# Normalising and splitting inside the first attention's slots, and the value split in the second attention's first steps

## The chip, the cores and the metric

One core of one Trainium2 chip. The metric is the device time of one execution of the whole kernel in microseconds; before, three runs took 3099.67 to 3103.95 us, with a median of 3102.08.

## What is computed

Two decoder layers on x of 4 x 512 tokens with 512 features, in six sublayers, each followed by a residual and a normalisation. The change touches the first two sublayers and, through a shared function, the fourth:

```python
x = layernorm(x + causal_attention(x) @ W_out.T)       # 16 heads of 32
# cross attention: rows of x[b] and ctx[b] (token index!) are split into 8 heads of 64 rows
q = x.reshape(B, 8, 64, 512);  k = ctx.reshape(B, 8, 64, 512);  v = ctx likewise
x = layernorm(x + gamma * softmax(q.T k / 8) applied to v)
x = layernorm(x + bitnet_ffn(x))
x = layernorm(x + rope_attention(x))                   # 16 heads of 32, 180 of 512 keys kept
x = layernorm(x + expert_ffn(x)); x = layernorm(x + nvfp4_ffn(x))
# layernorm(x) = (x - mean) / sqrt(var + 1e-5), over the 512 features
```

## The kernel before

Everything that goes into TensorE is written as a sum of two float16 parts, hi = float16(a) and lo = float16(a - hi), and a product is three matmuls (hi.hi, hi.lo, lo.hi). `core.x` holds all 16 tiles of 128 tokens in float32. A sublayer is one or more blocks; in a block the five engines run their own programs, at its end they meet, and after a sublayer SyncE clears that sublayer's semaphores (`sublayer`, line 62).

`attention` (line 495) is shared by three sublayers. It runs over units of 8 heads (8 units in the first, 4 in the second, 8 in the third) in a pipeline of steps: in `step` s, unit s is prepared (projections, in the first and third attention), unit s - 1 gets its scores and their maxima, and unit s - 2 gets its exponentials and values. Each step has eight slots, one per head, in two halves of four; slots come in pairs (j = 0 and 1). In a slot TensorE writes score tiles (L552, with the mask L556) and scores for the maxima (L586, L590), between them a projection (L794), and the values of the head before (L572). ScalarE computes each exponential twice, as float32 `p_exp` and float16 `p_hi` (L650), two tiles before and two after its part of the projection (L942). VectorE takes maxima (L708), the low part `p_lo` = `p_exp` - `p_hi` for the whole head (L688, `split_lo`), the sum's reciprocal and the scaling of the output (L696, L700) and the projection's low part (L947). At the end of each half the maxima are transposed (L620), negated and split (L738, L741), and SyncE sends them as rows to the stacks (L781); it also stores the projections (L880) and loads them as stacks (L870, L871). After both units of a batch `output_projection` runs (L818 to L855) and adds to `core.x`. The first two pairs of slots of a step are written out; in the first and second attention the last two are a register loop (`unrolled=False`, `pairs`). GpSimd has nothing in the slots of the first and second attention; in the third it multiplies by the cosine (L1542) and takes a low part (L1548).

`Startup` (line 185) loads and splits weights and x for the first attention through six staging slots, some at step 0 and some in the middle of steps 0 to 3 and 5 (L219, L239, L244). Its first `2 * DC` = 8 pieces gate the first projection.

Between the first and the second attention five things follow one another, each in a block of its own: `layernorm` (statistics L354, their aggregation L357, root L374, reciprocal L359, scaling L362); `split_tiles` (line 958), which splits x and the context in pieces of 128 x 2048 (ScalarE L997, VectorE L1003) and stores both parts in DRAM from GpSimd's queue (L1012); a block of memsets (L1041 to L1049) and the load of gamma; `split_from_dram` for the values (L317, L323, L329); and the second attention, whose first act is to load its stacks from DRAM (L1071), as x and the context are needed there with 64 rows of a head on the partitions.

Of the kernel before, what the change touches and what calls it, by code (L numbers as in the profile page):

```python
# [184 lines left out]

class Startup:
# [4 lines left out]
    WIDTH, SLOTS = 512, 6  # L191
# [253 lines left out]
def no_extra(engine, step):  # L445

    pass


def attention(core, cfg, q_stacks, k_stacks, v_hi, v_lo, v_at, prepare, finish, scratch, mask=None, mask_t=None,  # L450
# [30 lines left out]
    scores_done, full_done, exp_done, p_done = (core.sem(n) for n in ("scores_done", "p_exp_done", "p_hi_done", "p_lo_done"))  # L481
# [57 lines left out]
    with nc.Block() as block:  # L539
        @block.tensor  # L540
        def _(pe):
# [98 lines left out]
        def _(act):  # L640
            act.sem_inc(exp_done, CREDIT_S)
            def exps(c, h, j, tiles):
                n = HU * c + h
                act.wait_ge(p_done, n + 1)
                act.wait_ge(pv_done, n + 1)
# [7 lines left out]
            def slot(step, i, j):  # L653
# [5 lines left out]
                if on(step - 2):  # L659
                    exps(step - 2, h, j, tile_halves[1])  # L660

            for step in range(U + 2):
                aside("scalar")(act, step)
                if not (on(step - 2) or preparing(step)):
                    continue
# [8 lines left out]
            finish["scalar"](act, U - 1)  # L674

        @block.vector
        def _(dve):
# [34 lines left out]
            def slot(step, i, j):  # L712
# [13 lines left out]
                if preparing(step) and "vector_late" in prepare:  # L726
                    prepare["vector_late"](dve, step, i, j)

# [31 lines left out]
            finish["vector"](dve, U - 1)  # L760

        @block.gpsimd
        def _(pool):
            pool.sem_inc(pv_done, CREDIT)
            for step in range(U + 2):
                aside("gpsimd")(pool, step)
                if preparing(step) and "gpsimd" in prepare:
                    pairs(pool, step, 0, lambda step, i, j: prepare["gpsimd"](pool, step, i, j))

        @block.sync  # L770
        def _(sp):
            for step in range(U + 2):
                aside("sync")(sp, step)
                m = step - 1
                for half in range(2):
# [7 lines left out]
                    if step < U:  # L783
                        prepare["sync"](sp, step, half)

# [101 lines left out]
def causal_attention(core, a, scratch_hi, scratch_lo):  # L887
# [4 lines left out]
    with ExitStack() as scope:  # L892
# [13 lines left out]
        startup = Startup(core, a, w, wo, Route(core, a, scope), masks, (v_hi, v_lo), k_stack, scope)  # L906
        part_done, stored = core.sem("part_done"), core.sem("part_stored")
# [6 lines left out]
        def tensor(pe, u, i, j, n, bank):  # L914
# [3 lines left out]
            if j == 1 and u == 0 and isinstance(i, int) and i == 0:  # L918
# [16 lines left out]
        def scalar(act, u, i, j, n, bank):  # L935
            whole, hi, _ = operands(u, i, j, bank)
            if j == 0 and u >= 1:
                act.wait_ge(stored, 128 * (u - 1) + (64 if isinstance(i, int) else 128))
# [10 lines left out]
        def sync(sp, u, half):  # L949
# [5 lines left out]
                  dict(per_head=True, loads=6, parts=8, unrolled=False, tensor=tensor, scalar=scalar, vector=vector, sync=sync),  # L955
                  output_projection(core, cfg, wo, ot, loaded=startup.x_loaded), scope, masks[0], masks[1], startup.hooks())


def split_tiles(core, name, pieces, width, shape=None, store=None):

    nc, slots = core.nc, 3
    with ExitStack() as scope:
        raw = [core.sbuf(scope, "raw", width, F32) for _ in range(slots)]
        parts = [[core.sbuf(scope, "part", width, F16) for _ in range(2)] for _ in range(2)] if store else None
        loaded = [core.sem("raw_loaded") for _ in range(slots)]
        hi_done, lo_done = core.sem("hi_done"), core.sem("lo_done")
        stored = core.parts_stored

        def source(i):
            return pieces[i][0] if pieces[i][0] is not None and pieces[i][3] else raw[i % slots][:]

        def view(ap):
            return shape(ap) if shape else ap

        def dest(i, part):
            return parts[part][i % 2][:] if store else pieces[i][1 + part]

# [1009 lines left out]
```

## Time and profile before

| | us |
|---|---|
| median of three runs | 3102.08 (3099.67 to 3103.95) |
| the profiled execution | 3098.8 |
| its span | 3097.0 |
| first attention, until its last addition | 0 to 517.8 |
| no matmul | 517.8 to 653.6 |
| second attention from its first matmul | 653.6 to about 890 |

The span is the time from the first to the last instruction of the profiled execution. Mean granted clock of TensorE over it: 0.847 of full speed. Busy time says how long an engine had an instruction under way, not that it ran at its peak, and a wait counts only where it stands on the chain that sets the end. Times in a timeline are microseconds from the span's start.

### The profile page before, as it was taken

How to read it: one execution, taken by the hardware profiler on the slowest of the kernel's cores; microseconds unless marked ns; L12 is line 12 of the kernel's file. 1: busy time of each engine (PE TensorE's matmuls, PEld its weight loads, DVE VectorE, ACT ScalarE, POOL GpSimd, SP SyncE). 2: the span in 40 equal slices, each digit the busy share in tenths (PEclk: the TensorE clock that was granted, in tenths of full speed). 3: DMA queues.
4: the chain of work that ended last, by engine and by line, in shares of the span. 5: the costliest groups of instructions: out<-in, count | busy, mean ns of one | idle time of the engine just before them, and what ended most of it. 6: DMA issues, size and time to landing. Idle time of an engine off the chain costs nothing. (4 is left out here: it accounts for less than half of the span.)

```text
span 3097.0 us, 45529 instructions
## 1 busy us (share of the span) xinstructions
PE 2283.6 (74%) x15813; PEld 1193.0 (39%) x15813; DVE 1688.6 (55%) x2900; ACT 936.9 (30%) x1757; POOL 256.7 (8%) x215
## 2 busy tenths in 40 slices
PE   4788885059832996367667377299999999999994
PEld 2455553015521443133334255144444444444442
DVE  4566675559857776455666433544435445444423
ACT  2345453126633554233435121111111111111110
POOL 2000000100000000021110211100101101100102
PEclk9899996559965998666676689599999999999997
DMA  4232110452112000211110210201010110100001
GB/s 119 79 93 66 52 35 1 163 134 65 22 78 86 0 0 1 71 58 36 40 32 25 109 55 1 104 19 41 0 41 0 41 41 0 41 0 0 0 0 54
DMA packets 103284, 139.44 MB, mean 45 GB/s; under 512 B 27248, under 2 KB 70384, under 8 KB 101104
## 3 DMA queue, kind: packets, MB, share of 16 engines
q1 hardware_dynamic: 97776, 120.89, 12.8%
q0 software_dynamic: 5376, 16.80, 1.5%
q8 instruction: 83, 1.36, 0.2%
q14 instruction: 49, 0.40, 0.0%
HBM read 106.46 MB, written 30.85 MB: 44 GB/s over the span
## 5 line engine op out<-in xcount | busy, mean ns | idle before, releaser
L794 PE MATMUL bank<-xt_hi,w 128*128 x2048 | 631.7, 385 | 96.2 <-POOL w L1886 96.2
L1813 DVE SCALAR_TENSOR_TENSOR inner<-bank,gelu 128x512 f32<-128x512 f32 x128 | 88.5, 691 | 594.6 <-PE bank L794 594.6
L794 PE MATMUL bank<-xt_lo,w 128*128 x1024 | 394.7, 385 | 0.0
L1750 PE MATMUL bank<-w,inner_part 128*128 128x512 f16 x1536 | 342.0, 379 | 0.0
L650 ACT ACTIVATE p_exp<-bank 128x512 f32<-128x512 f32 (+4 forms) x512 | 271.2, 530 | 226.0 <-PE bank L552 116.4
L794 PEld LDWEIGHTS bank<-xt_hi,w 128*128 128x128 f16 x2048 | 203.1, 99 | 348.7 <-issue 114.4
L708 DVE TENSOR_REDUCE top<-bank 128x2 f32<-128x360 f32 (+8 forms) x512 | 263.6, 544 | 107.3 <-PE bank L586 99.3
L688 DVE TENSOR_TENSOR p_lo<-p_exp,p_hi 128x1280 f16<-128x1280 f32 (+2 forms) x160 | 249.6, 1560 | 79.5 <-ACT p_hi L650 45.5
L1780 ACT ACTIVATE gelu<-bank 128x512 f32<-128x512 f32 x128 | 76.4, 597 | 691.6 <-PE bank L794 691.5
L650 ACT ACTIVATE p_hi<-bank 128x512 f16<-128x512 f32 (+4 forms) x512 | 273.8, 535 | 0.0
L1750 PEld LDWEIGHTS bank<-w,inner_part 128*128 128x128 f16 x1536 | 150.3, 98 | 181.2
L1886 POOL TENSOR_TENSOR w<-code,s_lo 128x768 f16 x64 | 114.6, 1811 | 900.9 <-DVE w L1857 900.9
L586 PE MATMUL bank<-k_stack,q_stack 96*128 96x180 f16 (+5 forms) x512 | 126.7, 308 | 79.7 <-DVEq L744 38.1
L552 PE MATMUL bank<-q_stack,k_stack 98*128 (+5 forms) x384 | 137.6, 392 | 44.8 <-ACT p_hi L650 33.2
L586 PE MATMUL bank<-xt_lo,xt_hi 128*128 128x512 f16 (+1 forms) x128 | 56.7, 443 | 146.8 <-DMA k_b<-ctx_parts_lo 136.5
L794 PEld LDWEIGHTS bank<-xt_lo,w 128*128 128x128 f16 x1024 | 101.4, 99 | 123.5 <-issue 6.4
L572 PE MATMUL bank<-v_hi,p_hi 90*128 90x33 f16 (+2 forms) x1152 | 109.1, 183 | 27.1 <-DVE p_lo L688 26.5
L572 PEld LDWEIGHTS bank<-v_hi,p_hi 128*128 128x128 f16 (+1 forms) x1152 | 96.3, 99 | 53.6 <-DVE p_lo L688 43.9
L586 PEld LDWEIGHTS bank<-k_stack,q_stack 96*128 96x128 f16 (+1 forms) x512 | 53.1, 110 | 141.8 <-DVE top L708 44.4
L572 PE MATMUL bank<-v_hi,p_lo 90*128 90x33 f16 (+2 forms) x1152 | 106.2, 182 | 0.0
L572 PE MATMUL bank<-v_lo,p_hi 90*128 90x33 f16 (+2 forms) x1152 | 106.1, 182 | 0.0
L1542 POOL TENSOR_TENSOR by_cos<-flat,cos 128x512 f32<-128x512 f32 (+1 forms) x32 | 29.5, 920 | 884.6 <-ACT flat L1504 884.6
(219 smaller groups left out, 3937.3 us busy)
## 6 DMA issues: line engine op xcount, KB each, us to landing
q_stack<-qk_parts_hi SPq DMA_DIRECT2D x64, 128.0 KB, 2.3
raw<-in_ctx_t SPq DMA_DIRECT2D x8, 1024.0 KB, 6.0
qk_parts_hi<-qk_part SPq DMA_DIRECT2D x48, 128.0 KB, 2.0
qk_parts_lo<-qk_part SPq DMA_DIRECT2D x48, 128.0 KB, 1.9
raw<-in_x_t SPq DMA_DIRECT2D x16, 256.0 KB, 4.6
k_stack<-qk_parts_hi SPq DMA_DIRECT2D x32, 128.0 KB, 2.9
q_stack<-qk_parts_lo SPq DMA_DIRECT2D x32, 128.0 KB, 2.7
x<-in_x SPq DMA_DIRECT2D x4, 1024.0 KB, 7.5
```

The lines of the kernel that those rows point to most:

```text
L552: last = nc.tensor.matmul(bank[0:kn, 0:BANK - q0], ks[b][0:r, ds(h * keys + k0, kn)], qs[b][0:r, ds(h * BANK + q0, BANK - q0)], start=(n = ...
L572: last = nc.tensor.matmul(out, pp[j][0:kn, at:at + P], vv[0:kn, ds(col, dv1)], start=(t == tiles[0] and m == 0), stop=(t == tiles[-1] and ...
L586: last = nc.tensor.matmul(bank[:, i * keys:i * keys + w], qs[b][0:rows, ds(h * BANK + qt * P, P)], ks[b][0:rows, ds(h * keys, w)], start=( ...
L650: nc.scalar.activation(dst[0:kn, cfg.offset[t]:cfg.offset[t] + w], s_banks[t % n_s][0:kn, 0:w], ACT.Exp, scale=cfg.scale).then_inc(done, 1)
L688: nc.vector.tensor_tensor(p_lo[j][0:kmax, :], p_exp[j][0:kmax, :], p_hi[j][0:kmax, :], ALU.subtract).then_inc(p_done, 1)
L708: nc.vector.tensor_reduce(top[u % 2][:, ds(h * TB + qts[0], k)], ring[g % 2][:, 0:k * w].rearrange("p (q k) -> p q k", q=k), AX.X, ALU.max ...
L794: last = nc.tensor.matmul(out, lhs(a, c), rhs(b, c), start=(c == 0 and n == 0), stop=(c == chunks - 1 and n == 2 and not more))
L1542: nc.gpsimd.tensor_tensor(by_cos[k][:, 0:width(i)], flat[k][:, 0:width(i)], table(cos, i), ALU.mult).then_inc(cos_done, 1)
L1750: last = nc.tensor.matmul(core.psum[4 + t][:], part[p][n][:, t * P:(t + 1) * P], w[j][n % 2][q][:, (4 + n // 2) * GROUP:(5 + n // 2) * GROUP],
L1780: nc.scalar.activation(gelu[n % 2][:], core.psum[2 * (n % 2)][:], ACT.Gelu_apprx_tanh, scale=1 / W_SCALE).then_inc(gelu_done, 1)
L1813: nc.vector.scalar_tensor_tensor(inner[n % 2][:], core.psum[2 * (n % 2) + 1][:], H_SCALE / W_SCALE, gelu[n % 2][:], ALU.mult, ALU.mult).th ...
L1886: nc.gpsimd.tensor_tensor(w[j][e][1][:, at], values(e), s_lo[:], ALU.mult).then_inc(w_lo_done, 1)
```

## The change

- A class `RowNorm` does the normalisation per tile of 128 tokens: statistics of four tiles in slots 0 to 3 of steps 5, 7 and 9, the root on ScalarE at the end of slot 3, scaling in slots 4 to 7.
- A class `Handover` casts each scaled tile to its high part on ScalarE one slot later and subtracts on GpSimd another slot later, into `xt_hi`/`xt_lo`; SyncE stores a batch at steps 7 and 9. In the 16 slots of steps 6 and 7 it splits one tile of the context per slot: load and two stores from ScalarE's queue, copy and subtraction on GpSimd. The last four tiles of x follow after the attention's end (`*_end`), in the same block. It stages through `Startup`'s slots, which are four now.
- The separate `layernorm` and `split_tiles` are gone for this place.
- `attention`: every engine gets a hook at the end of each slot and of the block; in all three attentions the first 512 columns of `p_lo` are computed by GpSimd, as soon as the first tile of the head is there, the rest by VectorE; values and exponentials wait for both.
- The first attention is written out (`unrolled=True`).
- Second attention: memsets, value split and gamma are moved into its steps 0 and 1: values in 16 pieces of 128 x 512 through six slots, loads and casts by ScalarE, subtraction by GpSimd; TensorE waits for them at step 2. Only the values' columns of ones and zeros are set, by GpSimd; four memsets for the stacks' extra rows stay on VectorE, in step 0.

```diff
+class RowNorm:
+    def take_stats(self, dve, t):
+        nc.vector.bn_stats(stats, self.row(t)).then_inc(self.stats_done, 1)
+        if b:
+            dve.wait_ge(self.std_done, b)
+        dve.wait_ge(self.stats_done, t + 1)
+        nc.vector.bn_aggr(self.mean_var[:, 2 * k:2 * k + 2], stats).then_inc(self.mean_done, 1)
+    def take_root(self, act, b):
+        act.wait_ge(self.mean_done, TB * (b + 1))
+        if b:
+            act.wait_ge(self.rstd_done, b)
+        self.core.nc.scalar.activation(self.std[:], self.mean_var[:].rearrange("p (t k) -> p t k", k=2)[:, :, 1], ACT.Sqrt,
+                                       bias=self.core.eps[:, 0:1]).then_inc(self.std_done, 1)
...
+class Handover:
+    FIRST = 6
...
+    def due(self, step, h, late):
+        b, k = divmod(Attention.HU * (step - 5) + h - late, 2 * Attention.HU)
+        return TB * b + k if 0 <= b < NB - 1 and k < TB else None
...
+    def scalar(self, act, step, i, j):
...
+        if t is not None:
+            self.x_hi(act, t)
+        if counted is not None and counted % TB == TB - 1:
+            self.norm.take_root(act, counted // TB)
+        if 0 <= k + 3 < NT:
+            n = k + 3
+            if n < Startup.SLOTS:
+                act.wait_ge(self.startup.lo_done, len(self.startup.pieces))
+            else:
+                act.wait_ge(self.c_lo_done, n - Startup.SLOTS + 1)
+            act.dma_start(self.raw(n)[:], self.ctx[n * P:(n + 1) * P, :]).then_inc(self.c_loaded[n % Startup.SLOTS], 16)
+        if 0 <= k - 2 < NT:
+            n = k - 2
+            act.wait_ge(self.c_lo_done, n + 1)
+            for dram, part in zip(self.ctx_parts, self.c_part[n % 2]):
+                act.dma_start(dram[n * P:(n + 1) * P, :], part[:]).then_inc(self.c_stored[n % 2], 16)
+    def gpsimd(self, pool, step, i, j):
...
+            pool.wait_ge(self.c_loaded[k % Startup.SLOTS], 16 * (k // Startup.SLOTS + 1))
+            if k >= 2:
+                pool.wait_ge(self.c_stored[k % 2], 32 * (k // 2))
+            nc.gpsimd.tensor_copy(hi[:], self.raw(k)[:]).then_inc(self.c_hi_done, 1)
+            pool.wait_ge(self.c_hi_done, k + 1)
+            nc.gpsimd.tensor_tensor(lo[:], self.raw(k)[:], hi[:], ALU.subtract).then_inc(self.c_lo_done, 1)
...
+    def vector_end(self, dve):
+        for t in range(3 * TB, NT):
+            self.norm.take_stats(dve, t)
+        for t in range(3 * TB, NT):
+            self.norm.scale_row(dve, t)
+    def sync_end(self, sp):
+        self.store(sp, 2)
+        self.store(sp, 3)
+        sp.wait_ge(self.x_stored, 32 * NB)
...
-    WIDTH, SLOTS = 512, 6
+    WIDTH, SLOTS = 512, 4
...
             def values(u, h, j):
                 pe.wait_ge(p_done, n + 1 + CREDIT)
+                pe.wait_ge(first_done, n + 1 + CREDIT)
...
             def exps(c, h, j, tiles):
                 act.wait_ge(p_done, n + 1)
+                act.wait_ge(first_done, n + 1)
...
             def split_lo(n, j):
-                nc.vector.tensor_tensor(p_lo[j][0:kmax, :], p_exp[j][0:kmax, :], p_hi[j][0:kmax, :], ALU.subtract
+                nc.vector.tensor_tensor(p_lo[j][0:kmax, BANK:], p_exp[j][0:kmax, BANK:], p_hi[j][0:kmax, BANK:], ALU.subtract
...
         def _(pool):
+            def slot(step, i, j):
+                if on(step - 2):
+                    n = HU * (step - 2) + 2 * i + j
+                    pool.wait_ge(exp_done, KT * n + 1 + CREDIT_S)
+                    pool.wait_ge(pv_done, n + 1)
+                    nc.gpsimd.tensor_tensor(p_lo[j][0:kmax, 0:BANK], p_exp[j][0:kmax, 0:BANK], p_hi[j][0:kmax, 0:BANK],
+                                            ALU.subtract).then_inc(first_done, 1)
+                if preparing(step) and "gpsimd" in prepare:
+                    prepare["gpsimd"](pool, step, i, j)
+                aside("gpsimd_slot")(pool, step, i, j)
...
-                  dict(per_head=True, loads=6, parts=8, unrolled=False, tensor=tensor, scalar=scalar, vector=vector, sync=sync),
+                  dict(per_head=True, loads=6, parts=8, unrolled=True, tensor=tensor, scalar=scalar, vector=vector, sync=sync),
...
+        def scalar_begin(act, step):
+            if step > 0:
+                return
+            for i in range(RAW):
+                load_piece(act, i)
+            for i, (_, hi, _) in enumerate(pieces):
+                act.wait_ge(raw_loaded[i % RAW], 16 * (i // RAW + 1))
+                nc.scalar.copy(hi, source(i)).then_inc(v_hi_done, 1)
+                if 1 <= i <= len(pieces) - RAW:
+                    act.wait_ge(v_lo_done, i)
+                    load_piece(act, i + RAW - 1)
...
+        def tensor_begin(pe, step):
+            if step == 1:
+                pe.wait_ge(rows_set, 2)
+            if step == 2:
+                pe.wait_ge(rows_set, 4)
+                pe.wait_ge(ones_set, 2 * DC)
+                pe.wait_ge(v_lo_done, len(pieces))
...
-                core.sublayer(lambda: layernorm(core, out=out if n == last - 1 else None, **norm))
+                if norm:
+                    core.sublayer(lambda: layernorm(core, out=out if n == last - 1 else None, **norm))
```

## Rows read from the trace of the kernel before

**Rows 1.** The page's first part: busy time of each engine, share, instructions.

```profile
PE 2283.6 (74%) x15813; PEld 1193.0 (39%) x15813; DVE 1688.6 (55%) x2900; ACT 936.9 (30%) x1757; POOL 256.7 (8%) x215
```

**Rows 2.** Stretches: length, busy PE, PEld, DVE, ACT, POOL, clock, DMA share, GB/s.

```profile
133.00:500.00 367.00, 309.28 (x3427) 192.55 (x3425) 246.03 (x494) 197.09 (x544) 0.00 (x0) 0.93 0.20 56
517.83:653.59 135.76, 0.00 (x0) 0.00 (x1) 70.24 (x70) 24.28 (x14) 12.05 (x16) 0.51 0.42 138
694.25:836.00 141.75, 128.25 (x1471) 75.39 (x1470) 128.48 (x179) 92.86 (x184) 0.00 (x0) 1.00 0.24 51
1350.00:1710.00 360.00, 253.94 (x2391) 144.38 (x2389) 225.29 (x471) 160.41 (x319) 43.67 (x51) 0.68 0.11 33
```

**Rows 3.** Timeline of all engines, 517 to 654 us: start, duration, instruction [idle before].

```profile
517.14 0.69 DVE L855 TENSOR_TENSOR x<-bank,x 128x512 f32<-128x512 f32 x1 [1.90 <-PE bank L794]
...
521.11 9.59 DVE L354 BATCH_NORM_STATS2 stats<-x 128x6 f32<-128x512 f32 x16 [3.27 <-PEq L70]
530.62 1.15 DVE L357 BATCH_NORM_AGGREGATE mean_var<-stats 128x2 f32<-128x6 f32 x16
...
532.43 7.38 DVE L362 TENSOR_SCALAR x<-x,mean_var,rstd 128x512 f32<-128x512 f32 x16
...
607.60 3.47 DVE L1045 MEMSET k_b<- 3x4096 f16 x1 [0.91 <-issue]
...
643.44 0.66 SPq L1071 DMA_DIRECT2D xt_hi<-x_parts_hi  x1
...
653.59 0.61 PE L586 MATMUL bank<-xt_lo,xt_hi 128*128 128x512 f16 x1 [136.49 <-DMA k_b<-ctx_parts_lo]
```

**Rows 4.** Timeline lines of GpSimd, VectorE (third attention) and ScalarE (second attention).

```profile
1311.12 1.26 POOL L1542 TENSOR_TENSOR by_cos<-flat,cos 128x512 f32<-128x512 f32 x1 [723.79 <-ACT flat L1504]
1314.39 1.15 POOL L1548 TENSOR_TENSOR qk_part<-rotated,qk_part 128x512 f16<-128x512 f32 x1 [2.00 <-ACT qk_part L1510]
...
1311.87 1.06 DVE L1533 TENSOR_TENSOR by_sin<-swapped,sin 128x512 f32<-128x512 f32 x1
1509.90 0.69 DVE L1533 TENSOR_TENSOR by_sin<-swapped,sin 128x512 f32<-128x512 f32 x1
...
688.61 1.28 ACT L650 ACT_TABLE_LOAD   x1 [47.96 <-PE bank L552]
689.91 0.60 ACT L650 ACTIVATE p_exp<-bank 128x512 f32<-128x512 f32 x1
```

**Rows 5.** DMA issues with KB and median us to landing; then one of the timeline.

```profile
qk_parts_hi<-qk_part SPq DMA_DIRECT2D x48, 128.0 KB, 2.0
ctx_parts_lo<-part POOLq DMA_DIRECT2D x4, 512.0 KB, 5.3
...
42.45 0.95 SPq L880 DMA_DIRECT2D qk_parts_lo<-qk_part  x2
```

**Rows 6.** A stretch of the second attention's step 1 (the clock is third from the end).

```profile
656.00:668.00 12.00, 12.00 (x28) 1.69 (x26) 9.10 (x14) 0.00 (x0) 0.00 (x0) 0.50 0.30 57
```

**Rows 7.** Stretches of one pair of slots, first attention: written out, then looped twice.

```profile
388.59:398.02 9.43, 9.10 (x116) 6.16 (x114) 7.76 (x17) 6.47 (x18) 0.00 (x0) 1.00 0.01 2
303.94:314.91 10.97, 9.90 (x124) 6.42 (x121) 7.95 (x17) 6.47 (x18) 0.00 (x0) 1.00 0.00 0
410.29:421.59 11.30, 9.98 (x124) 6.41 (x121) 8.00 (x17) 6.47 (x18) 0.00 (x0) 1.00 0.01 2
```

**Rows 8.** Timeline of ScalarE in the written pair.

```profile
388.93 0.60 ACT L650 ACTIVATE p_exp<-bank 128x512 f32<-128x512 f32 x1 [0.92 <-PE bank L556]
...
392.00 0.58 ACT L942 CAST qk_part<-bank 128x512 f16<-128x512 f32 x1 [1.22 <-PE bank L794]
```

**Rows 9.** Low part in each attention, ns min/median/max; waits of the third, total, times, longest.

```profile
L688 DVE TENSOR_TENSOR p_lo<-p_exp,p_hi x64: 1478/1480/1493, 113.0 to 498.5; 128x1280 f16<-128x1280 f32 x64
...
L688 DVE TENSOR_TENSOR p_lo<-p_exp,p_hi x32: 2279/2291/2293, 694.3 to 880.3; 128x2048 f16<-128x2048 f32 x32
...
L688 DVE TENSOR_TENSOR p_lo<-p_exp,p_hi x64: 1210/1222/1437, 1360.7 to 1707.8; 90x1024 f16<-90x1024 f32 x64
...
PE bank L572 <- DVE p_lo L688: 24.9, 36, 1.1
```

**Rows 10.** Timeline, TensorE's first projection.

```profile
23.14 0.61 PE L794 MATMUL bank<-xt_hi,wqkv 128*128 128x512 f16 x1 [6.44 <-DVE wqkv L244]
```

More of the change, by code:

```diff
@@ L442, in __init__, with no_extra @@
         self.max_groups = [(0, 1), (2, 3)] if 2 * keys <= BANK else [(0,), (1,), (2,), (3,)]
-def no_extra(engine, step):
+def no_extra(*_):
     pass
@@ L660, in slot @@
                     exps(step - 2, h, j, tile_halves[1])
+                aside("scalar_slot")(act, step, i, j)
             for step in range(U + 2):
                 aside("scalar")(act, step)
[L664 to L665 removed]
                 for j in range(2):
@@ L764, in _ @@
             pool.sem_inc(pv_done, CREDIT)
+            pool.sem_inc(first_done, CREDIT)
+            kmax = max(cfg.key_tiles)
+            def slot(step, i, j):
[8 more added lines that the diff above has]
+                aside("gpsimd_slot")(pool, step, i, j)
             for step in range(U + 2):
                 aside("gpsimd")(pool, step)
-                if preparing(step) and "gpsimd" in prepare:
-                    pairs(pool, step, 0, lambda step, i, j: prepare["gpsimd"](pool, step, i, j))
+                pairs(pool, step, 0, slot)
+            aside("gpsimd_end")(pool)
         @block.sync
@@ L1056, in cross_attention @@
-        heads = lambda t: t[:].rearrange("p (h e) -> p h e", e=DH)
-        value = lambda part, c: v[part][:, c * VT:(c + 1) * VT].rearrange("p (h e) -> p h e", e=DH + 1)[:, :, 0:DH]
-        split_from_dram(core, [(ctx_t[c * P:(c + 1) * P, :], value(0, c), value(1, c)) for c in range(DC)], DH)
+        value = lambda part, c: v[part][:, c * VT:(c + 1) * VT].rearrange("p (h e) -> p h e", e=DH + 1)
+        RAW, PIECE = 6, 8
+        raw = [sb("raw", PIECE * DH, F32) for _ in range(RAW)]
+        pieces = [(ctx_t[c * P:(c + 1) * P, n * PIECE * DH:(n + 1) * PIECE * DH],
+                   *(value(part, c)[:, n * PIECE:(n + 1) * PIECE, 0:DH] for part in range(2)))
+                  for n in range(NB) for c in range(DC)]
@@ new lines, in cross_attention, with load_piece @@
+        raw_loaded = [core.sem("raw_loaded") for _ in range(RAW)]
+        v_hi_done, v_lo_done, rows_set, ones_set, gamma_loaded = (
+            core.sem(n) for n in ("v_hi_done", "v_lo_done", "rows_set", "ones_set", "gamma_loaded"))
+        source = lambda i: raw[i % RAW][:].rearrange("p (h e) -> p h e", e=DH)
+        def load_piece(act, i):
+            act.dma_start(raw[i % RAW][:], pieces[i][0]).then_inc(raw_loaded[i % RAW], 16)
+        def scalar_begin(act, step):
[9 more added lines that the diff above has]
+                    load_piece(act, i + RAW - 1)
@@ new lines, in gpsimd_begin, with vector_begin @@
+        def gpsimd_begin(pool, step):
+            if step > 0:
+                return
+            for c in range(DC):
+                for part, fill in enumerate((1.0, 0.0)):
+                    nc.gpsimd.memset(value(part, c)[:, :, DH:DH + 1], fill).then_inc(ones_set, 1)
+            for i, (_, hi, lo) in enumerate(pieces):
+                pool.wait_ge(v_hi_done, i + 1)
+                nc.gpsimd.tensor_tensor(lo, source(i), hi, ALU.subtract).then_inc(v_lo_done, 1)
+        def vector_begin(dve, step):
+            if step == 0:
+                for n in range(2):
+                    nc.vector.memset(k_b[n][DH:DH + 3, :], 1.0).then_inc(rows_set, 1)
+                    nc.vector.memset(q_b[n][DH:DH + 1, :], 0.0).then_inc(rows_set, 1)
+            if step == 3:
+                dve.wait_ge(gamma_loaded, 16)
```

176 lines of the change are left out of this document (99 added, 77 removed).

## Prediction

> **What bounds the kernel now.** I read the page first: TensorE is busy for 74% of the span, VectorE 55%, GpSimd 8% [rows 1]. These are averages over six sublayers, so the next view is busy time by stretch [rows 2]. The reader is to see four stretches that the change touches. In the first attention's middle (133 to 500 us) TensorE is busy for 309 of 367 us and GpSimd not at all. Between the first attention's last addition and the second attention's first matmul (517.83 to 653.59 us) TensorE does nothing for 135.76 us. In the second attention's full steps (694 to 836 us) VectorE is busy for 128.5 of 141.8 us. In the third attention (1350 to 1710 us) no engine is full: 254 and 225 of 360 us. Then the timeline of the idle stretch [rows 3]: layernorm from 521.11, scaling until 532.43 + 7.38 = 539.8; then, block after block, the split of x and context through DRAM, memsets (one of them at 607.60) and the value split; stack loads from 643.44 to the first matmul at 653.59. It is a serial chain of short blocks, and all of it is waited for.
>
> **The change, part by part.**
>
> *The stretch between the attentions.* Three quarters of the layernorm, 12 of 16 tiles of the split of x, and all of the context split go into slots of the first attention. The memsets and the value split go beside steps 0 and 1 of the second. What stays serial after 517.83:
> (a) statistics of four tiles: 9.59/16 = 0.60 and 1.15/16 = 0.07 each [rows 3]. Here each is followed by waits on its own result, for which I allow 0.28, an estimate: 0.95 x 4 = 3.8.
> (b) root and reciprocal: 531.77 to 532.43 = 0.66 [rows 3], plus 1.28 for a table load [rows 4], which may now follow the wait: 1.9. (In layernorm only 0.66 parts the two, so there it lay under the statistics.)
> (c) the last four tiles: one scale 0.46, one cast 0.6, then GpSimd's four subtractions, one after the other, at 1.15 (a 128x512 f16<-f32 subtraction on GpSimd [rows 4]), handoffs 0.2: 5.9.
> (d) two stores of 512 KB for the last batch, then the wait: issue 1.0 and about 4.7 to land (5.3 for the same size from GpSimd's queue [rows 5]): 5.7.
> (e) block end and semaphore clearing: 521.11 - 517.83 = 3.3 before; the sublayer has some 15 semaphores more: 4.3.
> (f) stack loads to first matmul: 10.15 before [rows 3], plus 0.5 for the start and 3 because ScalarE's queue sends 1.5 MB of values at the same moment: 13.6. VectorE's four memsets of this step are two of 3.47 as at 607.60 [rows 3] and two of half the length, with gaps of 0.4 to 0.9: 12.0, so they end at about the same time and VectorE's first maxima wait for neither much longer.
> Sum 3.8 + 1.9 + 5.9 + 5.7 + 4.3 + 13.6 = 35.2, so 135.8 - 35.2 = **100.6 us saved**; with loads at 10 to 17 and stores at 4 to 8 it is 94 to 106. The value split itself, 16 pieces at 1.15 on GpSimd = 18.4 plus about 6 until the first piece is there, has until step 2, which begins 35 us after the first matmul (the first exponential is at 689.91 [rows 4]); its cover is step 1. If that were gone it would cost 25. The granted clock doesn't help: its mean over the 135.76 us is 0.51 [rows 2], so it fell to half within some 4 us of the pause, and it is still half at 656 to 668 with TensorE busy throughout [rows 6]. A pause of 35 us is long against that, so step 1 stays at the lower of the two levels (1.2 GHz).
>
> *Loop to straight code in the first attention.* Slots come in pairs. A straight pair (388.59 to 398.02) takes 9.43 us, the same pair from the loop 10.97 and 11.30, with the same VectorE and ScalarE work [rows 7]. Per step two pairs leave the loop: about 1.6 for the second, and half of that for the first, which holds the end of a half. So 2.4 to 3 per step over steps 1 to 5 and 1.5 in step 8: **-16** (bounds -22 and 0, if the pairs differ for another reason). Steps 6 and 7 are priced below.
>
> *The context split (steps 6 and 7).* Each of 16 slots gets one load and two stores on ScalarE's queue and two operations on GpSimd. An issue took 0.95/2 us on SyncE's queue [rows 5], so 1.4 per slot. In a straight pair ScalarE is busy for 6.47 of 9.43 us [rows 7], idle for 3.0, of it 0.92 ahead of a head and 1.22 ahead of the projection's cast [rows 8], and 2.8 goes in: covered on paper, but it stands behind a head's exponentials, ahead of the next. There is a ring, too: GpSimd's piece k waits for the store of piece k-2, which ScalarE issues at the end of slot k; that lands after 2.0 [rows 5]; then two operations at 1.15 (the copy has no row; between 0.5 and 1.15, I take 1.15 as the nearest), and ScalarE's next load waits for them: 1.4 + 2.0 + 2.3 + 0.3 = 6.0 per slot against 5.65 now (half of 11.30, a pair of step 7 [rows 7]). So steps 6 and 7 gain nothing from straight code and lose: **+8** (0 to +24).
>
> *Roots in slots.* Steps 5, 7 and 9 each hold a square root. ScalarE waits there for VectorE's statistics, which stand behind the subtraction of the same head (0.94 + 0.95 + waits = 2.1), then two table loads of 1.28 [rows 4] and 0.3: 5.0. Its idle time, some 1.2 at this place and 1.2 while the projection runs [rows 8], covers part: 2.6, 2.6, and 3.8 in step 9, where nothing is projected. **+8** (+3 to +16). Twelve casts of 0.6 on ScalarE, statistics and scales (12 x 0.95 and 12 x 0.5) on VectorE: VectorE has more freed than that; ScalarE +1.5 in step 9. By the Trainium skill (ScalarE: Activation LUTs, "What ACT_TABLE_LOAD costs") a switch also has a drain of 1380 ns ahead of the load; by that the six switches would cost 8 more. Here the activation follows its load within 0.02 us [rows 4]; what stands before the load this row can't show.
>
> *The low part's first bank on GpSimd.* This is in all three attentions. VectorE takes 1.48, 2.29 and 1.22 us for 1280, 2048 and 1024 columns [rows 9]: 1.05 ns a column, so 512 fewer free 0.54. GpSimd needs 1.15, and may begin with the head's first tile. First attention: TensorE-bound, 64 slots, TensorE's waits for maxima there are small: **-4** (-8 to 0). Second: 24 slots in which VectorE is nearly without a gap, 128.5/24 = 5.35 us of work each; but TensorE is busy for as long [rows 2], so the next limit is near: I take 0.4 of the 0.54, 22 times: **-9** (-13 to 0). Third: no engine is full [rows 2], and TensorE waits for the low part itself, 24.9 us in 36 waits [rows 9]; there GpSimd starts only one tile, 1.0 us, ahead, and ends at about VectorE's own start + 0.3. I take 0.2 x 64 = **-12** (-25 to +8). New waits: TensorE's values, and ScalarE's exponentials two heads on, wait for both halves; behind GpSimd's wait stand its rotary products of the same slot, which VectorE needs only a slot later.
>
> *Start.* Four staging slots for six: the first projection at 23.14 had waited 6.44 us for the eighth piece's low part [rows 10], behind VectorE's memsets. The fifth and sixth load now leave only after VectorE's first subtractions, and not before the memsets: **+1** (0 to +4). Collisions on GpSimd and VectorE in steps 6 and 7: **+2** (0 to +8).
>
> Sum: -100.6 - 16 + 8 + 8 + 1.5 - 4 - 9 - 12 + 1 + 2 = **-121**. The profiled execution took 3098.8 (span 3097.0), 3.3 below the median of 3102.1, within the runs' spread; 3102 - 121 = 2981.
>
> **Rivals.**
> *Given back in the slots* (about 3030). The gap closes (-100) but the pairs gain nothing, the ring costs 1.5 a slot (+24), roots are exposed whole (+15), GpSimd's halves move nothing: -100 + 24 + 15 + 3 = -58 to -75. For it: ScalarE gets work between heads where TensorE waits for its result. Against: 3 us of its idle time per pair, and a straight pair that was seen at 9.43.
> *More from the halves* (about 2950). VectorE's 0.54 counts in nearly every slot (-8, -13, -24), roots +5, ring +3: about -150. For it: VectorE's load in the second attention. Against: TensorE's is as large.
> *GpSimd holds VectorE up: slower.* In the third attention's start a 128x512 product on VectorE took 1.06 us with GpSimd's running since 1311.12 until 1312.38, and 0.69 alone [rows 4]: it ended 0.55 after GpSimd's. VectorE's low part in the third attention ranges from 1210 to 1437 ns, in the others it doesn't vary, and there GpSimd is idle [rows 9]. VectorE's subtraction, with two inputs from SBUF like this one, would wait up to 1.15 in each of 160 slots: +184, with no gain from the halves (-96 for the rest): 3102 - 96 + 184 = 3190. It turns slower from 96/160 = 0.6 us lost per slot. Against: GpSimd's half can begin after the first of four tiles, some 2 us ahead of VectorE's; only in the third attention (two tiles) do they meet. The Trainium skill (SBUF — State Buffer, "SBUF: two separate sides") states the rule behind this: the port pair is an exclusive lock, the first to start holds it for its whole instruction, and the other is blocked. By that rule, the trace agrees in this row.
> *The moved work isn't hidden, the gap stays.* The tail needs over 60 us, because stores or memsets are slow: 3015 to 3030. The rows give no reason.
>
> **How the numbers follow.** Forecast's own case (2955 to 3012) 0.66; given back 0.13; more from the halves 0.14; gap half closed 0.04; GpSimd holds VectorE up 0.03, of which 0.02 end slower. The range 2942 to 3022 leaves out the slow rival, most of the half-closed gap and part of each neighbour. A measurement can tell 0.2%, 6 us, from no change. Faster 0.97, same 0.01, slower 0.02.
>
> **What would show it.** Right: the first matmul of the second attention about 35 us after the last addition of the first (wrong if over 45); pairs of some 9.5 in steps 2 to 5; some 6 us a slot in steps 6 and 7 with ScalarE waiting for the context's low part; a hole of 4 to 5 us on ScalarE around each root; periods near 5.0 in the second attention; VectorE's subtraction at 0.94, 1.75 and 0.68 us, and not longer. Wrong: subtraction durations that spread upwards; GpSimd ending after VectorE with TensorE waiting for it; slots of 6 us in steps 2 to 5.

## The result and the profile after

The changed kernel takes 2987.6 us (median of four runs, 2982.8 to 2994.5) against 3103.0 for the kernel before, run beside it: a ratio of 0.9635, 95% interval 0.9622 to 0.9648, or 115 us less. The forecast was 2981. The profiled execution is the longest of its four (2994.45, span 2992.6), so its rows show 104 us less; the same kernel was profiled once more later (span 2989.4).

The page's first part after, against [rows 1]: GpSimd has doubled, VectorE lost 96 us of work, TensorE is busy for 76% of a shorter span.

```profile
PE 2268.2 (76%) x15813; PEld 1193.0 (40%) x15813; DVE 1592.6 (53%) x2887; ACT 940.5 (31%) x1786; POOL 505.4 (17%) x431
```

Stretches after, in the columns of [rows 2] (length, busy time of PE, PEld, DVE, ACT and POOL, granted clock, DMA share, GB/s): the first attention's middle, the idle stretch from last addition to first matmul, the second attention's full steps, the third attention.

```profile
131.00:487.00 356.00, 294.50 (x3342) 191.27 (x3340) 232.54 (x526) 200.89 (x538) 108.52 (x97) 0.92 0.30 87
522.67:561.45 38.78, 0.00 (x1) 0.04 (x2) 16.56 (x18) 7.54 (x13) 14.30 (x20) 0.55 0.61 143
602.00:743.50 141.50, 132.81 (x1517) 78.69 (x1516) 121.02 (x182) 93.84 (x187) 27.13 (x23) 0.98 0.24 52
1256.00:1616.00 360.00, 255.13 (x2433) 146.52 (x2431) 216.37 (x483) 162.44 (x323) 116.71 (x115) 0.72 0.12 34
```

The second row answers to the 135.76 us of before: 38.78, so 97.0 of the time went there. The timeline of that stretch, shortened:

```profile
521.98 0.69 DVE L1040 TENSOR_TENSOR x<-bank,x 128x512 f32<-128x512 f32 x1 [1.90 <-PE bank L979]
...
526.09 0.18 DVE L208 BATCH_NORM_AGGREGATE norm_mean_var<-norm_stats 128x2 f32<-128x6 f32 x1
526.31 0.30 ACT L214 ACTIVATE norm_std<-norm_mean_var,eps 128x4 f32<-128x4 f32 x1 [15.21 <-DVE norm_mean_var L208]
526.64 0.18 DVE L219 RECIPROCAL norm_rstd<-norm_std 128x4 f32<-128x4 f32 x1 [0.36 <-ACT norm_std L214]
...
528.12 4.70 POOL L272 TENSOR_TENSOR xt_lo<-x,xt_hi 128x512 f16<-128x512 f32 x4 [17.10 <-ACT xt_hi L268]
...
532.86 0.36 SPq L314 DMA_DIRECT2D x_parts_hi<-xt_hi  x1
533.26 0.51 SPq L314 DMA_DIRECT2D x_parts_lo<-xt_lo  x1
541.29 0.66 SPq L1226 DMA_DIRECT2D xt_hi<-x_parts_hi  x1
541.35 3.92 ACTq L1171 DMA_DIRECT2D raw<-in_ctx_t  x6
...
548.36 5.57 SPq L1226 DMA_DIRECT2D xt_lo<-ctx_parts_hi  x2
...
555.75 3.10 SPq L1226 DMA_DIRECT2D k_b<-ctx_parts_lo  x1
```

Read it by the prediction's letters: (a) statistics end 3.6 us after the addition (3.8 forecast); (b) root and reciprocal need 0.6 (1.9), since the table load ran ahead of ScalarE's wait (it started at 509.81); (c) scale, cast and GpSimd's four subtractions end at 532.82, 6.0 later (5.9); (d) and (e) the stores and the block's end take until 541.29, 8.5 (10.0); (f) the stack loads up to the first matmul at 561.45 take 20.2 (13.6): SyncE's issues, 0.6 each at first, stretch to 2.8 and 3.1. The value split had cover enough: its last subtraction ends at 574.9, and the first low part of step 2 starts at 599.1.

Where the rest went is read from one landmark: SyncE's first transfer of the negative maxima's high part, which ends each half of a step. Distances in us between such transfers, and to the ends of the span:

| stretch | before | changed | changed, again | before, written out | low part whole | six slots | four pairs |
|---|---|---|---|---|---|---|---|
| start to step 1's first half | 81.9 | 88.3 | 88.3 | 81.3 | 88.4 | 76.9 | 91.8 |
| to the end of step 5 | 235.0 | 222.0 | 219.0 | 224.0 | 228.3 | 217.6 | 218.9 |
| steps 6 and 7 | 106.7 | 117.1 | 115.1 | 98.6 | 117.1 | 101.7 | 103.1 |
| step 8 | 47.5 | 44.0 | 44.7 | 45.8 | 49.2 | 44.7 | 43.8 |
| to the second attention's first half | 199.0 | 106.6 | 106.9 | 201.4 | 105.3 | 105.8 | 104.4 |
| second attention, to step 4's end | 168.7 | 165.6 | 165.7 | 168.7 | 174.5 | 163.3 | 163.5 |
| to the third attention's first half | 501.1 | 502.2 | 498.4 | 498.0 | 500.6 | 498.6 | 498.6 |
| third attention, to step 8's end | 349.8 | 340.7 | 341.6 | 349.0 | 349.9 | 341.4 | 341.6 |
| to the end | 1407.3 | 1406.2 | 1409.6 | 1407.4 | 1410.6 | 1407.2 | 1406.1 |

The changed kernel lost 6.3 us at the start and 10.4 in steps 6 and 7, and gained 13.0, 3.6, 92.4, 3.1 and 9.1 in the other rows of the attentions. So the gap carries nearly everything, and within the first attention gain and loss cancel: step 8 ends at 471.32 for 471.13, and the last addition, after step 9 with its root, 4.8 later than before (522.67 for 517.83). Two executions of one kernel differ in these rows too, by up to 3.8 us (columns "changed" and "changed, again").

### The profile page after: what moved, and what is told of

The parts are those of the page before. It is cut to its first block and busy times, and to the rows that moved or that the text cites. A ratio compares the mean times of both kernels' runs of the same rounds, so it can differ in the third digit from the quotient of the medians.

```text
span 2992.6 us, 44439 instructions
## 1 busy us (share of the span) xinstructions
PE 2268.2 (76%) x15813; PEld 1193.0 (40%) x15813; DVE 1592.6 (53%) x2887; ACT 940.5 (31%) x1786; POOL 505.4 (17%) x431
## 5 line engine op out<-in xcount | busy, mean ns | idle before, releaser
L876 DVE TENSOR_REDUCE top<-bank 128x1 f32<-128x512 f32 (+5 forms) x512 | 262.9, 543 | 103.4 <-PE bank L753 96.1
L943 POOL TENSOR_TENSOR p_lo<-p_exp,p_hi 128x512 f16<-128x512 f32 (+1 forms) x160 | 189.5, 1184 | 588.0 <-ACT p_hi L818 516.2
L856 DVE TENSOR_TENSOR p_lo<-p_exp,p_hi 128x768 f16<-128x768 f32 (+2 forms) x160 | 172.6, 1079 | 93.1 <-ACT p_hi L818 59.1
L753 PE MATMUL bank<-k_stack,q_stack 96*128 96x180 f16 (+4 forms) x512 | 122.7, 305 | 74.6 <-DVE top L876 38.6
L718 PE MATMUL bank<-q_stack,k_stack 98*90 98x512 f16 (+4 forms) x384 | 136.6, 389 | 54.8 <-ACT p_hi L818 47.3
L739 PE MATMUL bank<-v_hi,p_hi 128*128 128x33 f16 (+1 forms) x1152 | 105.2, 183 | 13.5 <-DVE p_lo L856 12.6
L739 PE MATMUL bank<-v_hi,p_lo 128*128 128x33 f16 (+1 forms) x1152 | 103.7, 181 | 0.0
L739 PE MATMUL bank<-v_lo,p_hi 128*128 128x33 f16 (+1 forms) x1152 | 103.6, 181 | 0.0
L753 PEld LDWEIGHTS bank<-k_stack,q_stack 96*128 96x128 f16 x512 | 52.8, 110 | 127.5 <-DVE top L876 58.0
```

The lines of the kernel that those rows point to most:

```text
L718: last = nc.tensor.matmul(bank[0:kn, 0:BANK - q0], ks[b][0:r, ds(h * keys + k0, kn)], qs[b][0:r, ds(h * BANK + q0, BANK - q0)], start=(n = ...
L739: last = nc.tensor.matmul(out, pp[j][0:kn, at:at + P], vv[0:kn, ds(col, dv1)], start=(t == tiles[0] and m == 0), stop=(t == tiles[-1] and ...
L753: last = nc.tensor.matmul(bank[:, i * keys:i * keys + w], qs[b][0:rows, ds(h * BANK + qt * P, P)], ks[b][0:rows, ds(h * keys, w)], start=( ...
L856: nc.vector.tensor_tensor(p_lo[j][0:kmax, BANK:], p_exp[j][0:kmax, BANK:], p_hi[j][0:kmax, BANK:], ALU.subtract).then_inc(p_done, 1)
L876: nc.vector.tensor_reduce(top[u % 2][:, ds(h * TB + qts[0], k)], ring[g % 2][:, 0:k * w].rearrange("p (q k) -> p q k", q=k), AX.X, ALU.max ...
L943: nc.gpsimd.tensor_tensor(p_lo[j][0:kmax, 0:BANK], p_exp[j][0:kmax, 0:BANK], p_hi[j][0:kmax, 0:BANK], ALU.subtract).then_inc(first_done, 1)
```

## Experiments

Ratios are to the kernel before, in the same series; the changed kernel's is 0.9635. A difference to the changed kernel in us is that of the ratios by 3101.

**1. The kernel before, written out.** The first attention's slots are straight code, the rest as before.

```diff
-  act.wait_ge(stored, 128 * (u - 1) + (64 if isinstance(i, int) else 128))
+  act.wait_ge(stored, 128 * (u - 1) + 64 * (i // 2 + 1))
-  dict(per_head=True, loads=6, parts=8, unrolled=False, ...
+  dict(per_head=True, loads=6, parts=8, unrolled=True, ...
```

> The kernel before, with the first attention's slots written out in place of the loop over the second to fourth pair; nothing else is changed. My theory (the -16 of the prediction): the two loop pairs per half cost 1.6 and 0.8 us more than straight ones, so steps 1 to 8 shrink by 2.4 to 3 each and the whole by about 16 us; intervals between low parts in the former loop pairs fall from 11.0 and 11.3 per pair to 9.4. Rival: the loop pairs are longer for another reason (the end of the half, DMA waits), and it gives 0 to 5.

Measured: 0.9944 (0.9924 to 0.9963), -17 us; the profiled span is 22.9 shorter, 21.5 of it by the end of the first attention. My theory holds. Steps 6 and 7 take 98.6 us for 106.7: that gain the changed kernel gives away.

**2. The low part whole on VectorE again** (changed kernel; the GpSimd operation and the waits for it go).

```diff
-  nc.vector.tensor_tensor(p_lo[j][0:kmax, BANK:], p_exp[j][0:kmax, BANK:], ...
+  nc.vector.tensor_tensor(p_lo[j][0:kmax, :], p_exp[j][0:kmax, :], ...
-  nc.gpsimd.tensor_tensor(p_lo[j][0:kmax, 0:BANK], ... ).then_inc(first_done, 1)
```

> The changed kernel with the low part of p whole on VectorE again, in all three attentions (no GpSimd operation, no wait for it). By what the two traces show, the GpSimd half is worth 11 us in the third attention, about 2.5 in the second and 0 to 4 in the first: 13 to 18 us slower than the changed kernel. The prediction had 4 + 9 + 12 = 25. Rival: the halves collide on GpSimd and VectorE and cost what they give, within 5 us of the changed kernel.

Measured: 0.9754 (0.9724 to 0.9784), 37 us slower than the changed kernel, its profiled span 31.0: twice what I expected. By the table: 11.5 in the first attention up to step 8's end, 8.9 in the second, 9.2 in the third. TensorE's waits say what the half does. In the same 360 us of the third attention it waited for VectorE's low part like this, with the half on GpSimd and without (us, times, longest; first the changed kernel):

```profile
PE bank L739 <- DVE p_lo L856: 10.7, 25, 1.1
```

```profile
PE bank L738 <- DVE p_lo L854: 24.4, 36, 1.1
```

**3. Six staging slots** for four. They are also the buffers of the context's loads.

```diff
-    WIDTH, SLOTS = 512, 4
+    WIDTH, SLOTS = 512, 6
```

> The changed kernel with six staging slots for the start, as before, in place of four. My theory: the first half's end (the first store of the negative maxima's high part), at 88.25 in the changed kernel and 81.94 before, comes back to about 82, so 6 us from the ring of four; little of it is lost later, total -5. The prediction had +1 for it. Rival: the start is later because of the added work on other queues, and the landmark stays within 1 us of 88.

Measured: 0.9559 (0.9533 to 0.9585), -24 us, five times what I expected. The first landmark is at 76.9 (11.4 earlier), and steps 6 and 7 take 101.7 us: ScalarE's load of piece k+3, which leaves in slot k, waits with four staging slots for GpSimd's piece k-1, of the slot before, and with six for piece k-3.

**4. Four pairs of context tiles** for two, slots left at four.

```diff
-  self.c_part = [[... for _ in range(2)] for _ in range(2)]
+  self.c_part = [[... for _ in range(2)] for _ in range(4)]
...
-            if k >= 2:
-                pool.wait_ge(self.c_stored[k % 2], 32 * (k // 2))
+            if k >= 4:
+                pool.wait_ge(self.c_stored[k % 4], 32 * (k // 4))
...
```

> The changed kernel with four pairs of context tiles in place of two, so GpSimd's piece k waits for the store of piece k-4. My theory: steps 6 and 7 took 117.1 us against 106.7 before because the ring turns once per two slots with stores landing in 3 to 5 us; with four they fall to 100 to 107, total -10 to -15. Rival: it is ScalarE's issues and GpSimd's operations themselves, and steps 6 and 7 stay above 113.

Measured: 0.9565 (0.9548 to 0.9583), -22 us; steps 6 and 7 take 103.1. So either cut opens the ring, which runs through both: the store of piece k-2, GpSimd's piece k, ScalarE's next load (k+4), and behind it in ScalarE's order the store of piece k-1, for which GpSimd's piece k+1 waits. The ring, in the changed kernel's timeline of step 7, GpSimd and then ScalarE:

```profile
384.14 0.61 POOL L307 CAST ctx_part<-raw 128x512 f16<-128x512 f32 x1 [7.30 <-DMA ctx_parts_lo<-ctx_part]
384.83 1.15 POOL L309 TENSOR_TENSOR ctx_part<-raw,ctx_part 128x512 f16<-128x512 f32 x1
385.94 1.15 POOL L943 TENSOR_TENSOR p_lo<-p_exp,p_hi 128x512 f16<-128x512 f32 x1
389.73 0.61 POOL L307 CAST ctx_part<-raw 128x512 f16<-128x512 f32 x1 [2.64 <-DMA ctx_parts_lo<-ctx_part]
...
386.01 0.34 ACTq L291 DMA_DIRECT2D raw<-in_ctx  x1
386.39 0.45 ACTq L296 DMA_DIRECT2D ctx_parts_hi<-ctx_part  x1
386.87 0.45 ACTq L296 DMA_DIRECT2D ctx_parts_lo<-ctx_part  x1
387.50 0.60 ACT L818 ACTIVATE p_exp<-bank 128x512 f32<-128x512 f32 x1 [5.10 <-POOL p_lo L943]
```

A store lands late (issued at 378.15, 5.9 us before GpSimd's copy starts), GpSimd waits 7.30 with the next head's low part behind it, ScalarE's load waits for GpSimd, and the exponentials behind ScalarE's issues wait 5.10. TensorE has a projection to work on until 386.8 and then waits 1.84 for ScalarE; over steps 6 and 7 such waits make 5.6 us, and none without the split (experiment 5). How long the 16 stores of the low parts take (us to landing, minimum, median, maximum):

```profile
DMA to landing us min/median/max: 1.8/2.8/5.9
```

**5. Without the context's split.** No loads, no ScalarE stores and no GpSimd operations of it; the context's parts are filled with x's low part, so that part of the computation is left out.

```diff
-        if 0 <= k + 3 < NT:
+        if False:
-        if 0 <= k - 2 < NT:
+        if False:
...
-        if 0 <= k < NT:
+        if False:
...
+        if step == 8:
...
```

> The changed kernel without the context's split: no loads, no stores on ScalarE's queue and no GpSimd operations of it in steps 6 and 7 (the context's parts are filled with x's low part by eight transfers of SyncE in step 8, so the second attention works on other numbers). My theory: from the end of step 6's first half to that of step 8's first half the changed kernel needs 111.4 us, with four pairs of tiles 96.1, the kernel before written out 92.5; without the split 90 to 93. So the operations themselves cost some 5 and the ring of two 15. Rival: the four pairs already hide all of it, and it gives 96.

Measured: 0.9579 (0.9555 to 0.9603), -17 us. Steps 6 and 7, one row each for the changed kernel, the one without the split, and six slots:

```profile
310.22:427.34 117.12, 97.19 (x996) 60.57 (x996) 72.04 (x157) 59.38 (x158) 55.26 (x51) 0.88 0.40 116
```

```profile
305.22:403.36 98.14, 86.66 (x996) 56.83 (x996) 67.51 (x157) 58.76 (x157) 23.28 (x20) 1.00 0.23 66
```

```profile
294.50:396.23 101.73, 86.82 (x996) 56.70 (x996) 71.92 (x157) 59.48 (x158) 55.65 (x51) 1.00 0.47 133
```

GpSimd's 32 us and ScalarE's issues cost 3.6 us when the ring is open (101.7 - 98.1) and 19.0 when it is closed (17.0 in the changed kernel's second execution). Of the 19, 10.5 are TensorE's own busy time (97.2 for 86.7) with the same 996 matmuls: with its pauses in the ring the granted clock is 0.88 over the stretch (0.91 in the second execution), where the other two show 1.00.

**6. The values' loads after the stack loads.**

```diff
+            for half in range(2):
+                act.wait_ge(core.prepared[0][half], 96)
             for i in range(RAW):
                 load_piece(act, i)
```

> The changed kernel in which ScalarE sends the loads of the second attention's values only when all stack loads of step 0 have landed. My theory: the stack loads need 20.2 us to the first matmul because 1.5 MB of values go at the same moment; without them 13.6, as in the prediction, so the first end of a half in the second attention comes 6 us earlier after the gap. The value split then ends later but still ahead of step 2. Total -4 to -6. Rival: the stack loads are slow by themselves (SyncE issues them in 5.6 us for two), nothing changes, or step 2 waits for the values and it is slower.

Measured: 0.9594 (0.9564 to 0.9623), -13 us. The stack loads' first and last issue, then the first matmul:

```profile
530.77 0.66 SPq L1228 DMA_DIRECT2D xt_hi<-x_parts_hi  x1
...
538.42 0.61 SPq L1228 DMA_DIRECT2D k_b<-ctx_parts_lo  x1
```

```profile
541.43 0.58 PE L753 MATMUL bank<-xt_lo,xt_hi 128*128 128x512 f16 x1 [30.04 <-DMA k_b<-ctx_parts_lo]
```

20.2 us became 10.7, the issues stay at 0.6, and from the last addition's end (512.12) to the first matmul it is 29.3 us for 38.8. That is 9.5 of the 13 us; the rest is not located. The Trainium skill (DMA: Bandwidth & Descriptors, "Issuing engines are not separate DMA queues") states that transfers interleave on the same 16 engines whichever engine issued them; the rows agree. VectorE is next: its memsets end at 544.07, and its first maximum starts at 544.11.

**7. Without the roots' tables** (another function in place of the square root, so x is scaled by another number).

```diff
-  ... self.mean_var[:]...[:, :, 1], ACT.Sqrt,
+  ... self.mean_var[:]...[:, :, 1], ACT.Identity,
```

> The changed kernel with a function that needs no other table in place of the square root, in all four places (x is scaled by another number): neither of the two table loads around each is left. The prediction had 2.6, 2.6 and 3.8 us for those in the slots and 1.9 in the tail. By the two traces I expect 2.7 less in step 9, 2 to 3 in steps 5 and 7 each, nothing in the tail: -7 to -9. Rival: in steps 5 and 7 ScalarE's idle time covers it, -3.

Measured: 0.9628 (0.9605 to 0.9651), -2 us, not told apart from the changed kernel's. Steps 6 and 7 take 112.1 (115.1 and 117.1), step 5 48.7 (49.7 and 49.9). The rival is nearer. Step 9's root in the changed kernel:

```profile
484.07 1.28 ACT L214 ACT_TABLE_LOAD   x1
486.02 0.30 ACT L214 ACTIVATE norm_std<-norm_mean_var,eps 128x4 f32<-128x4 f32 x1 [0.67 <-DVE norm_mean_var L208]
486.33 1.28 ACT L818 ACT_TABLE_LOAD   x1
487.63 0.60 ACT L818 ACTIVATE p_exp<-bank 128x512 f32<-128x512 f32 x1
```

The first load lies within the wait for VectorE's statistics, only the second is bare.

**8. The second attention written out** (its `unrolled=False` made True).

> The changed kernel with the second attention's slots written out too. If the loop costs there what it cost in the first (1.6 and 0.8 per pair and half), its four full steps shrink by 5 to 8 us, of which the last half ends at 743.5 now. Rival: TensorE is full there (132.8 of 141.5 us), so 0 to 3.

Measured: 0.9593 (0.9568 to 0.9619), -13 us. The second attention takes 160.9 up to step 4's end (165.6 and 165.7; without any change to it the other kernels' executions show 162.8 to 163.5), the stretch behind it 495.2 for 498.4 to 502.7. So 2 to 5 there and at least 3 behind; the rest of the 13 is not located.

**9. Six slots at the start only**, the context's loads kept to four.

```diff
-        return self.startup.raw[k % Startup.SLOTS]
+        return self.startup.raw[k % 4]
-                act.wait_ge(self.c_lo_done, n - Startup.SLOTS + 1)
+                act.wait_ge(self.c_lo_done, n - 4 + 1)
...
-    WIDTH, SLOTS = 512, 4
+    WIDTH, SLOTS = 512, 6
```

> Six staging slots for the start, but the context's loads still use four. It parts the two effects of six slots. My theory: the start alone gives 5 to 11 us (the first end of a half at 77 to 83 for 86 to 92), and the stretch from step 6's first half to step 8's stays at 109 to 111 us, since load k+3 still waits for piece k. Total -6 to -11. Rival: the ring is in the stores only, and the slots bring it down to 97 here too.

Measured: 0.9594 (0.9572 to 0.9616), -12 us beside the changed kernel of the same series (0.9633). First landmark at 78.2, steps 6 and 7 at 114.6: the start is worth 10 us, the ring is separate, and the rival falls. SyncE's weight loads and TensorE's first projection, first with four slots:

```profile
18.26 8.79 SPq L384 DMA_DIRECT2D raw<-in_l_qkv_t  x8
...
26.75 0.61 PE L979 MATMUL bank<-xt_hi,wqkv 128*128 128x512 f16 x1 [10.06 <-DVE wqkv L409]
```

```profile
4.81 16.79 SPq L384 DMA_DIRECT2D raw<-in_l_qkv_t  x8
```

```profile
22.98 0.61 PE L979 MATMUL bank<-xt_hi,wqkv 128*128 128x512 f16 x1 [6.29 <-DVE wqkv L409]
```

With four, no weight piece leaves before VectorE's first subtraction at 17.56, behind its memsets.

**10. The changed kernel again.**

> The changed kernel once more, beside the two others: its first four runs spread over 12 us and its profiled one was the longest. If the spread is in how TensorE's clock is granted, other steps at a lower clock will show, and the median lies between 2982 and 2990.

Measured: 0.9633 (0.9605 to 0.9661), median 2986.6, 2981.6 to 2997.1. It confirms the first figure.

**11. Together:** six slots, three pairs of context tiles, late values, the second attention written out.

> The changed kernel with six staging slots for four, three pairs of context tiles for two, the values' loads behind the stack loads, and the second attention written out. Singly, against the changed kernel's median of 2987.6, six slots gave -26 (start and ring), four pairs -22 (ring only, the same 15 us in steps 6 and 7), late values -13 (7 to 9 of it in the gap) and the written-out second attention -12. If ring, start, gap and second attention are separate: -11 - 15 - 8 - 5 = -39, so 2949, range 2940 to 2956. Rival: the changed kernel's four runs were high ones and part of every single gain is that, and the sum is nearer to 2955.

Measured: 0.9496 (0.9473 to 0.9518), median 2949.6 (2935.9 to 2949.8): 43 us below the changed kernel by the ratios, 37 by the medians of this series, and 5.0% below the kernel before. The median is the 2949 that was expected; the parts are less so. In the profiled execution the first landmark is at 80.9, where six slots alone had 76.9 and 78.2, and steps 6 and 7 took 106.7, not 102 (at a clock of 0.97 and 0.93), while the second attention up to step 4's end took 157.6 and the stretch behind it 491.4.

## Why the prediction was right, and where it was not

**Right.** The gap: (a) to (e) sum to 18.6 measured for 21.6 forecast, and the whole to 38.8 for 35.2, so 97.0 saved for 100.6; it was under the bound of 45.

Loop to straight code: -16 forecast for steps 1 to 5 and 8, -12.7 measured alone (experiment 1), and as forecast nothing of it is left in steps 6 and 7, where it would have been another 8.1.

Steps 6 and 7: the text gave them no gain from straight code and +8 for the context, with one root (2.6) and the collisions (2) on top, 12.6 in all; they took 8.4 and 10.4 more than before, and the ring that the text described is the cause (experiments 3 to 5). Against the kernel without the split a slot is 1.2 us longer (19.0/16); the forecast's 6.0 stood 1.3 above half a straight pair. That the terms fit so well is partly luck: GpSimd's copy takes 0.61, not 1.15, and a store lands after 2.8 and up to 5.9, not 2.0.

Third attention: -12 forecast, -9.1 and -8.2 measured. VectorE's low part took what was worked out in the first two attentions (0.94 and 1.75 forecast), but not in the third (0.68 forecast). GpSimd's in all three, then VectorE's in each:

```profile
L943 POOL TENSOR_TENSOR p_lo<-p_exp,p_hi x160: 1148/1155/1962, 112.8 to 1602.3; 128x512 f16<-128x512 f32 x96, 90x512 f16<-90x512 f32 x64
...
L856 DVE TENSOR_TENSOR p_lo<-p_exp,p_hi x64: 945/948/1841, 117.2 to 501.4; 128x768 f16<-128x768 f32 x64
...
L856 DVE TENSOR_TENSOR p_lo<-p_exp,p_hi x32: 1748/1758/1759, 602.8 to 786.7; 128x1536 f16<-128x1536 f32 x32
...
L856 DVE TENSOR_TENSOR p_lo<-p_exp,p_hi x64: 686/774/953, 1266.6 to 1603.3; 90x512 f16<-90x512 f32 x64
```

In the third attention the median is 774 ns against a minimum of 686, a mild form of the spread that the prediction named as a sign of being wrong; the half still gained 9.2 us there (experiment 2). No run parts the causes of this spread. Single cases show what a wait of one engine for the other looks like:

```profile
391.53 0.95 DVE L856 TENSOR_TENSOR p_lo<-p_exp,p_hi 128x768 f16<-128x768 f32 x1
...
497.73 1.41 DVE L856 TENSOR_TENSOR p_lo<-p_exp,p_hi 128x768 f16<-128x768 f32 x1 [1.80 <-ACT p_hi L818]
```

```profile
391.53 1.96 POOL L943 TENSOR_TENSOR p_lo<-p_exp,p_hi 128x512 f16<-128x512 f32 x1
...
497.17 1.16 POOL L272 TENSOR_TENSOR xt_lo<-x,xt_hi 128x512 f16<-128x512 f32 x1
```

Both start at 391.53, VectorE's takes its usual 0.95 and GpSimd's 0.8 more than alone. At 497.17 GpSimd is first, and VectorE's, begun at 497.73, ends 0.8 after GpSimd's. The Trainium skill's rule that was cited with the slow rival, one engine holds the ports and the other is blocked, agrees in both directions. In the first two attentions the medians are the undisturbed durations, so it is rare there; the slow rival needed 0.6 us lost in every slot.

**"Start, +1 (0 to +4)": mis-sized.** Measured +6.3, and 10.0 by experiment 9. The text saw that the fifth and sixth load leave after the memsets. It missed that all eight weight pieces then go round a ring of four, load, cast, subtraction, one after the other, and that the next four pieces do too. Of the 10.0, 3.8 are there at the first projection (26.75 for 22.98) and 3.1 more at the next piece of TensorE's work (36.58 for 29.75).

**(f) "3 because ScalarE's queue sends 1.5 MB at the same moment": mis-sized.** It is 9.5 (20.2 with, 10.7 without, experiment 6). The allowance was a guess on top of the 10.15 of before, which were themselves right.

**"First attention: -4" for the low part: mis-sized, too small.** By experiment 2 it is worth 11.5 (15.7 against the second execution). The forecast looked at TensorE's waits for the maxima and called them small. It left out the end of each half, where VectorE negates and splits the maxima and only then lets TensorE's next scores go (L913, the last line of `end_half`). TensorE's waits for that, from 112 us to step 8's end, with the half on GpSimd and without:

```profile
PE bank L753 <- DVEq L913: 11.5, 13, 1.8
```

```profile
PE bank L752 <- DVEq L911: 17.6, 13, 2.6
```

That is 6.1 of the 11.5. The waits for the maxima themselves grow by 2.7 (11.4 to 14.1), and a wait of TensorE for the low part is in neither list of this stretch; the rest is not located.

**"Second: -9": right by itself (8.9 by experiment 2), but the stretch gained only 3.1,** or some 5.4 in six other executions. Its pairs of slots take 11.2 to 11.7 us, 5.6 to 5.8 a slot (11.5 to 12.1 a pair before), and not the 5.0 a slot that the prediction named; TensorE is busy there for 132.8 of 141.5 us. The kernel with the low part whole needs 5.8 us more than the kernel before for the same work on VectorE. The granted clock of steps 2 to 4 was 0.96, 1.00 and 1.00 before and 0.94, 0.94 and 0.97 there. Why it is lower is open: no run tells it.

**Roots "+8": too high.** Leaving the tables out gives 2, within the noise. Around the root of step 9 ScalarE's hole is 3.6 us (484.05 to 487.63), where the forecast had 5.0, partly covered. In the rows of experiment 7 the whole switch back, from the root's end (486.02 + 0.30) to the next exponential's start, takes 1.31 us; on the other side the load starts 0.02 us after the last exponential's end (483.70 + 0.35). The Trainium skill (ScalarE: Activation LUTs, "What ACT_TABLE_LOAD costs") counts about 1283 ns for the load and 1380 ns for a drain, 2.66 us for every switch. The load agrees; the drain does not show in these rows, and it would have made the forecast 8 higher.

The misses at the start, in the loads and in the second attention (5 + 7 + 6) and those in the first attention's low part, the roots and (a) to (e) (7 + 6 + 3) have opposite signs and nearly cancel. So the mechanisms of the gap and of the ring were right, and that the sum, -121, came within 6 us of -115 is in part luck.

## What to carry to other kernels

Work moved into another stage's slots costs little as instructions (3.6 us for 16 pieces here) and much as a ring (17 to 19): count the slots in which a buffer must come round, and set its depth by the latest landing (5.9 here), not by the median of a quiet stretch (2.0). When a staging ring is made smaller to free memory, look at every loop that shares it. A transfer needed at once should not share its moment with one that is not needed for another 20 us.

## What was not expected of the hardware

The granted clock can differ between two executions at the same place of the same code. In the second attention's step 3 TensorE pauses for 2.2 us for the last addition, then writes the scores of a head, 16 matmuls of 512 columns. These 16 in the changed kernel and in the one with six slots, whose second attention is the same (the clock is third from the end):

```profile
656.34:663.08 6.74, 6.74 (x16) 2.39 (x17) 2.51 (x5) 4.13 (x8) 1.16 (x1) 0.50 0.00 0
```

```profile
624.37:627.88 3.51, 3.51 (x17) 1.57 (x18) 2.12 (x5) 2.78 (x6) 1.16 (x1) 1.00 0.00 0
```

After the same pause the clock fell to 1.2 GHz in one execution and stayed at 2.4 in the other: 6.7 us for 3.5. Step 3 took 51.9 us in the one and 48.7 in the other, which is this difference. What decides between the two no run shows. A difference of 3 us between two profiled executions says little for that reason, unless the clock of the stretch is beside it.
